# Decoder layer on one core: softplus taken batch by batch, bias products over 192 of 256 keys, two subtractions on GpSimd

**Profiler page.** The page is one execution under the profiler, slowest core; times in us unless marked ns, Lnnn a source line. Parts: engine busy times, 40 slices in busy tenths (PEclk is TensorE's granted clock), DMA queues, the critical chain, the costliest instruction groups (busy, mean ns, idle before and its releaser), DMA issues.

```text
span 495.0 us, 8238 instructions
## 1 busy us (share of the span) xinstructions
PE 443.0 (89%) x2779; PEld 222.4 (45%) x2780; DVE 323.5 (65%) x621; ACT 199.4 (40%) x392; POOL 222.6 (45%) x239
## 2 busy tenths in 40 slices
PE   5899958976999999999999998878899999999993
PEld 3455213322344444444444443533446666666652
DVE  2597888999987788877887766467303333343344
ACT  2556407544554575645855567111011111221120
POOL 2000119978886789855998489000450111111001
PEclk9999966999999999999999999979799999999998
DMA  8799961262192623933454210493110000000000
GB/s 229 131 241 149 268 223 44 86 108 85 45 150 87 105 88 100 221 109 101 157 171 170 65 45 1 163 361 114 35 51 0 11 15 8 11 11 11 12 1 8
DMA packets 39367, 49.39 MB, mean 100 GB/s; under 512 B 4664, under 2 KB 32673, under 8 KB 39334
## 3 DMA queue, kind: packets, MB, share of 16 engines
q1 hardware_dynamic: 36322, 46.65, 35.8%
q0 software_dynamic: 1056, 2.10, 1.4%
q10 hardware_dynamic: 1956, 0.21, 0.4%
HBM read 40.72 MB, written 8.91 MB: 100 GB/s over the span
## 4 chain that ended last, share of the span: by engine, by line
PE 65%; DVE 20%; issue 7%; DMA 3%; POOL 3%; ACT 1%; POOLq 0%; SPq 0%; DVEq 0%
PE ps L1086 14%; PE ps L841 8%; PE ps L1102 8%; PE ps L872 6%; PE ps L868 6%; DVE arena L1381 4%; PE ps L914 4%; DVE arena L1397 4%; PE ps L901 4%; DVE arena L1440 3%; PE ps L741 3%; PE ps L1094 2%; DMA arena<-arena 2%; PE ps L754 1%; PE ps L953 1%
## 5 line engine op out<-in xcount | busy, mean ns | idle before, releaser
L1262 ACT ACTIVATE arena<-ps 128x512 f32<-128x512 f32 x128 | 76.1, 595 | 98.0 <-PE ps L901 97.8
L1397 DVE TENSOR_REDUCE arena<-ps 128x2 f32<-128x512 f32 x128 | 86.6, 685 | 26.6 <-PE ps L872 24.4
L619 POOL TENSOR_TENSOR arena<-arena 128x512 f32<-128x512 f32 x60 | 76.8, 1280 | 38.2 <-DVE arena L1440 38.2
L613 POOL TENSOR_TENSOR arena<-arena 128x512 f32<-128x512 f32 x64 | 90.2, 1411 | 0.3
L1086 PE MATMUL ps<-arena 128*128 x176 | 77.5, 593 | 0.6 <-ACT arena L1288 0.6
L1440 DVE TENSOR_TENSOR_SCAN arena<-ps,arena 128x512 f32<-128x512 f32 x60 | 72.8, 1213 | 2.3 <-ACT ps L1225 1.2
L841 PE MATMUL ps<-arena,identf 128*128 128x512 f32 x128 | 67.6, 617 | 0.0
L1225 ACT ACTIVATE ps<-arena 128x255 f32<-128x255 f32 x128 | 60.4, 473 | 11.3 <-DVEq L1567 11.3
L868 PE MATMUL ps<-arena 48*128 48x256 bf16 x256 | 50.5, 278 | 14.6 <-ACT arena L1262 4.4
L1665 DVE TENSOR_TENSOR arena<-arena,ps 128x1024 f32<-128x1024 f32 x11 | 13.4, 1221 | 66.1 <-ACT arena L1292 51.5
L872 PE MATMUL ps<-hank_hi,flip 128*128 128x512 f16 x128 | 51.0, 398 | 0.0
(11 more groups left out here) (200 smaller groups left out, 534.6 us busy)
## 6 DMA issues: line engine op xcount, KB each, us to landing
arena<-bc_d SPq DMA_DIRECT2D x32, 512.0 KB, 4.1
arena<-in_L_ffn_Wg SPq DMA_DIRECT2D x8, 512.0 KB, 5.6
arena<-in_L_ffn_Wu SPq DMA_DIRECT2D x8, 512.0 KB, 6.0
arena<-in_L_ffn_Wd SPq DMA_DIRECT2D x4, 1024.0 KB, 11.4
arena<-kp_d SPq DMA_DIRECT2D x8, 384.0 KB, 7.9
arena<-qp_d SPq DMA_DIRECT2D x8, 384.0 KB, 10.0
qp_d<-arena SPq DMA_DIRECT2D x4, 384.0 KB, 10.1
kp_d<-arena SPq DMA_DIRECT2D x4, 384.0 KB, 9.8
```

The source lines that it names most:

```text
L613: g.tensor_tensor(dBu[m % 3], dtu[:, :, b * SEQ:(b + 1) * SEQ], over_k(bcr[c % BC_RING][:, m % 2, 0, :]), ALU.mult).then_inc(dbu_ready, 1)
L619: g.tensor_tensor(h, h, over_k(bcr[m // 2 % BC_RING][:, m % 2, 1, :]), ALU.mult).then_inc(hc_ready, 1)
L1262: A(prob[2 * (slot % 2) + kt][:, pr * HALF:(pr + 1) * HALF], ps[:, 2 + n % 2, :], ACT.Exp).then_inc(p_ready, 1)
L1397: v.tensor_reduce(negm[b % 2][:, qt, 2 * pair:2 * pair + 2], ps[:, bank, :].rearrange("p (h k) -> p h k", h=2), axis=AX.X, op=ALU.max).the ...
```

**Starting point.**

| stretch of the span, us | what runs | length | PE busy | DVE busy | POOL busy | granted clock |
|---|---|---|---|---|---|---|
| 63 to 74 | end of the first softplus | 11.0 | 6.33 | 9.95 | 1.00 | 0.66 |
| 74 to 88 | states 0 to 3 | 14.0 | 12.07 | 11.34 | 13.84 | 0.72 |
| 88 to 130 | states 4 to 13, second softplus | 42.0 | 33.60 | 40.87 | 34.00 | 1.00 |
| 150 to 188 | most of batch 1 | 38.0 | 36.46 | 29.91 | 29.73 | 1.00 |
| 188 to 246 | most of batch 2 | 58.0 | 55.84 | 46.49 | 44.07 | 1.00 |
| 246 to 306 | rest of the loop | 60.0 | 56.38 | 44.59 | 48.41 | 1.00 |
| 306 to 366 | tail of the loop, routing | 60.0 | 51.14 | 30.96 | 14.92 | 0.85 to 0.90 |
| 366 to 495 | experts | 129.0 | 119.42 | 47.76 | 15.27 | 0.99 |

**Reference program.**

```python
# attention: the bias depends on key - query, clipped at +-63
rel = jnp.clip(pos[None, :] - pos[:, None] + 63, 0, 126)
scores = jnp.einsum('bhqd,bhkd->bhqk', q, k) / sqrt(8) + rel_pos[rel].mean(axis=-1)
x = layernorm(x + (softmax(scores) @ v) @ wo.T)
# state-space layer, 16 states, 256 channels
dt = softplus(dt_low @ dt_proj_w + dt_proj_b)
state = state * exp(dt * A) + (dt * u) * B_t        # over 256 steps
y = (sum over states of state * C_t) + D * u
x = layernorm(x + y * silu(x))
# one of four experts for each token
x = layernorm(x + top_w * (silu(x @ Wg[e]) * (x @ Wu[e])) @ Wd[e])
```

**Change tried.** Softplus is done for one batch of 256 tokens at a time, in steps of 512 elements instead of 1,024: batch 0 before the first state, batches 1, 2 and 3 as one step in each of the states 0 to 29. The bias product of A covers the 192 keys in which the bias of a query tile varies, that of B three instead of four blocks of 64 queries; the constant beyond is subtracted from the band beforehand. The third parts of the second half of q and k are formed on GpSimd. The product that only keeps TensorE busy has 384 columns instead of 512, and the early weight loads start two slots later.

```diff
+BAND = P + QB
-        hank_hi = sb("hank_hi", [P, KT, SEQ], F16)
+        hank_hi = sb("hank_hi", [P, KT, BAND], F16)
...
+        SOFT_STEPS = len(LOG1P) + 1
...
+        def far_a(qt):
+            return hankel[:, qt, SEQ - 1:SEQ] if qt == 0 else hankel[:, qt, 0:1]
+        def far_b(qt):
+            return hankel2[:, SEQ // QB - 1, SEQ - 1:SEQ] if qt == 0 else hankel2[:, 0, 0:1]
...
-                if slot == 2 * QUADS:
+                if slot == 2 * QUADS + 2:
                     sp.wait_ge(dtu_ready, BATCH)
...
-                if b >= 2 and qd % 2 == 0 and early:
+                if slot >= 2 * QUADS + 2 and qd % 2 == 0 and early:
                     load_gate_up(*early.pop(0))
...
             def weigh_input(b):
-                pool.wait_ge(dt_ready, b // 2 + 1)
+                pool.wait_ge(dt_ready, b + 1)
...
+            for n in range(2):
+                pool.wait_ge(part_ready[n][1], 2)
+                g.tensor_tensor(parts[n][2][:, :, HALF:TOK], rest[n], parts[n][1][:, :, HALF:TOK],
+                                ALU.subtract).then_inc(part_ready[n][2], 1)
             weigh_input(0)
             pool.wait_ge(scan_in, 1)
             inject(0)
             inject(1)
-            weigh_input(1)
...
-                if m in (STATES + 6, STATES + 9):
-                    weigh_input(2 + (m > STATES + 6))
+                if m % SOFT_STEPS == 2 and 0 < m // SOFT_STEPS < BATCH:
+                    weigh_input(m // SOFT_STEPS)
...
             def keep_warm(count, bank=7):
                 for _ in range(count):
-                    mm(ps[:, bank, :], flip[:, :], hank_hi[:, :, :].rearrange("p q k -> p (q k)"), start=True,
+                    mm(ps[:, bank, 0:KT * BAND], flip[:, :], hank_hi[:, :, :].rearrange("p q k -> p (q k)"), start=True,
                        stop=True)
...
             def bias_a(bank, b, pair, qt):
-                mm(ps[:, bank, :].rearrange("p (h k) -> p h k", h=2), flip[:, :],
-                   hank_hi[:, qt:qt + 1, :].broadcast_to([P, 2, SEQ]), start=False, stop=True,
+                mm(ps[:, bank, :].rearrange("p (h k) -> p h k", h=2)[:, :, QB * qt:QB * qt + BAND], flip[:, :],
+                   hank_hi[:, qt:qt + 1, :].broadcast_to([P, 2, BAND]), start=False, stop=True,
                    skip_group_check=True).then_inc(turned, 1)
...
-                for c in range(SEQ // QB):
+                for c in range(kt, kt + BAND // QB):
                     last = mm(view[:, :, c * QB:(c + 1) * QB],
...
-            def softplus(hf, step):
+            def softplus(b, step):
-                poly, e = ta[:, :, half(hf)], spt[:, :, half(hf)]
+                cols = slice(b * SEQ, (b + 1) * SEQ)
+                poly, e = ta[:, :, cols], spt[:, :, cols]
...
-            v.tensor_copy(hank_hi[:, :, :], hankel)
-            link(v.tensor_copy(hank2[:, :, :], hankel2))
-            link(v.tensor_tensor(hank2[QB:P, :, :], hankel2[QB:P, :, :], hank2[QB:P, :, :], ALU.subtract))
+            for qt in range(KT):
+                v.tensor_scalar(hank_hi[:, qt, :], hankel[:, qt, QB * qt:QB * qt + BAND], far_a(qt), None, ALU.subtract)
+            for qt in range(KT):
+                two = slice(2 * (1 - qt), 2 * (1 - qt) + 2)
+                link(v.tensor_scalar(hank2[:, two, :], hankel2[:, two, :], far_b(qt), None, ALU.subtract))
+            for qt in range(KT):
+                two = slice(2 * (1 - qt), 2 * (1 - qt) + 2)
+                link(v.scalar_tensor_tensor(out=hank2[QB:P, two, :], in0=hankel2[QB:P, two, :], scalar=far_b(qt)[QB:P, :],
+                                            in1=hank2[QB:P, two, :], op0=ALU.subtract, op1=ALU.subtract))
...
-            chores = [lambda n=n: third_part(n, 1) for n in range(2)] + [lambda k=k: put_u(k, 1) for k in range(KT)] + \
-                     [lambda step=step: softplus(0, step) for step in range(len(LOG1P) + 1)]
+            chores = [lambda k=k: put_u(k, 1) for k in range(KT)] + \
+                     [lambda step=step: softplus(0, step) for step in range(SOFT_STEPS)]
...
                         if i % 2 == 0:
                             scan(m)
-                        elif b == 0 and 2 <= qd <= 6:
-                            softplus(1, 2 * (qd - 2) + i // 2)
+                        elif m < SOFT_STEPS * (BATCH - 1):
+                            softplus(1 + m // SOFT_STEPS, m % SOFT_STEPS)
```

More of the change, by code:

```diff
@@ L1349, in leave, with third_part @@
                                            op1=ALU.subtract).then_inc(dve_evac, 1)
-            def third_part(n, hf):
-                dve.wait_ge(part_ready[n][1], hf + 1)
-                v.tensor_tensor(parts[n][2][:, :, half(hf)], rest[n], parts[n][1][:, :, half(hf)],
+            def third_part(n):
+                dve.wait_ge(part_ready[n][1], 1)
+                v.tensor_tensor(parts[n][2][:, :, half(0)], rest[n], parts[n][1][:, :, half(0)],
                                 ALU.subtract).then_inc(part_ready[n][2], 1)
@@ L1372, in put_u @@
                                        op0=ALU.add, op1=ALU.mult).then_inc(u_ready, 1)
-            def softplus(hf, step):
-                poly, e = ta[:, :, half(hf)], spt[:, :, half(hf)]
+            def softplus(b, step):
+                cols = slice(b * SEQ, (b + 1) * SEQ)
+                poly, e = ta[:, :, cols], spt[:, :, cols]
                 if step == 0:
-                    dve.wait_ge(sp_exp, hf + 1)
+                    dve.wait_ge(sp_exp, b // 2 + 1)
                     link(v.tensor_scalar_mul(poly, e, LOG1P[-1]))
@@ L1383, in softplus @@
                 else:
-                    link(v.tensor_tensor(dts[:, :, half(hf)], dts[:, :, half(hf)], poly, ALU.add))
+                    link(v.tensor_tensor(dts[:, :, cols], dts[:, :, cols], poly, ALU.add))
                     dve.sem_inc(dt_ready, 1)
@@ L1408, in _ @@
             v.tensor_copy(xpT, bank[:, DM:DM + KT * XR].rearrange("p (k r) -> p k r", k=KT)).then_inc(dve_evac, 1)
-            third_part(0, 0)
+            third_part(0)
             dve.wait_ge(ld_ssm, N_SSM)
@@ L1413, in _ @@
             conv(0, 0)
-            third_part(1, 0)
+            third_part(1)
             conv(1, 0)
```

**Forecast.** It took softplus, then transfers, to bound the start, VectorE batch 0 and, newly, batch 1, and TensorE batches 2 and 3. Terms -4 -3 +3 -5.5 gave about -9: 489 us, range 484 to 495.

**Effect.** Run time went up by 1.2%.

The changed kernel takes 504.28 us (median of 11 runs; the kernel before 497.87 beside it): the ratio is 1.012, with a 95% interval of 1.0084 to 1.0156. One of its 11 runs took 612.64 us at a granted clock of 0.65 and is left out of the ratio as slow. The kernel is slower, where -9 us was forecast. The profiled execution took 505.63 us, its span is 503.9 us; that is 8.6 us more than the profiled execution of before.

A forecast was written before the change was run, and what follows sets the result against it.

The forecast's parts named there:

- the 0.95 assumed: States 0 to 29: each carries one softplus step of 512 elements, taken to last about 0.95 us on VectorE.
- Start of the loop, forecast -4 us: Before state 0: VectorE done near 68, but scores released only at 70.03 when transfers drained; about 4 us won, not 7.
- the term that took the third parts for work merely lifted off VectorE: Before state 0: half the softplus elements and two third parts gone from VectorE, which should be done near 68.
- Batch 0, forecast -3 us: First 16 states: VectorE sets the pace, some 3.5 us a state against 60 us in all before; 3 won.
- The term that was mis-sized: Batch 0: a softplus step of 1.85 us becomes about 0.95 with 512 elements, giving some 3.5 us a state.
- Batch 1, forecast +3 us: Batch 1 waited for TensorE; VectorE's 29.91 us grow by 0.95 a state and become the limit, about 3 lost.
- The step of reasoning that failed: Batch 1: TensorE busy 36.46 of 38 us, VectorE 29.91; steps cost time once VectorE becomes the limit, about 3 us.
- Batches 2 and 3, forecast -5.5 us: TensorE busy 55.84 of 58 us; narrower bias products save 0.11 us twice a state over 32 states, partly held by GpSimd.
- After the loop, forecast 0: After the last state: expert tiles and routing stay, so the sum has no term for them.
- The strongest case against the forecast: Whole kernel: dearer steps in batch 1, start kept at 74, lower clock after the loop; 501 us, slower given 0.05.
- the higher price beside GpSimd: In the slower case: 30 steps each pay more beside GpSimd, so batch 1 costs 8 us instead of 3.

**Why the prediction was wrong.**

The main cause of the slowdown: the ten softplus steps that stood beside states 4 to 13 became thirty, sixteen in batch 0 and fourteen in batch 1, and beside GpSimd's products such a step takes 1.39 us (the median) instead of the 0.95 assumed; in batch 1, where VectorE had seemed to have time for most of them, the fourteen steps cost 12.9 us (66.7 us with them, 53.9 with them left out). That is more than everything the rest of the change won: with the softplus of before put back the kernel took 0.9933 of the time before, with the new softplus alone 1.0133, with both 1.012.

Point by point, by the profiled executions:

1. *Start of the loop, forecast -4 us, measured -0.9.* The forecast let VectorE finish softplus near 68 us, with half the elements and without the two third parts, and the transfers set the start near 70. For softplus and the transfers this was right: with the new softplus alone in the kernel before, VectorE was done at 68.6 us and state 0 began 2.5 us earlier than before, at 73.11. What failed is the term that took the third parts for work merely lifted off VectorE. GpSimd needs 4.69 us for both (from 52.64 on); beside them a softplus step took 1.28 us instead of 0.68, TensorE idled 0.94 us for a maximum, and its granted clock fell to about half. These are the stretches from 53 to 60 us (length, busy time of PE, PEld, DVE, ACT and POOL, granted clock, share of the transfers, GB/s) of the kernel before, the changed kernel, and the changed kernel with the third parts alone put back on VectorE:

```profile
53.00:60.00 7.00, 6.98 (x26) 2.04 (x25) 5.47 (x9) 3.00 (x4) 0.00 (x0) 1.00 1.09 294
53.00:60.00 7.00, 6.38 (x14) 1.26 (x14) 3.90 (x6) 0.59 (x1) 4.34 (x2) 0.55 1.12 245
53.00:60.00 7.00, 6.82 (x26) 1.91 (x24) 5.23 (x10) 3.12 (x7) 0.00 (x0) 0.98 1.12 239
```

   So the clock fell with the third parts on GpSimd; the narrower products, which the third kernel has too, do not bring it down by themselves. The other kernels that were run agree: 0.51 to 0.55 with the third parts on GpSimd, 1.00 in the one without. TensorE's slower products gave the maxima their data late, and in the changed kernel VectorE finished at 71.9 us. With the third parts back it finished at 66.4 and state 0 began at 73.2; the total did not improve (505.6 us). By which of these waits GpSimd's work brings the clock down was not taken apart.

2. *Batch 0, forecast -3 us, measured +1.0.* The term that was mis-sized is the price of a step. The forecast halved 1.85 us with the elements, and so reckoned some 3.5 us for each of 16 states, against 60 us before (its own figures give 4 us won, not 3). The rows say otherwise: 1,024 elements take 1.21 alone and 1.92 beside GpSimd, 512 take 0.68 and 1.39, and a state takes 3.75 us. The surcharge of 0.7 us is a wait for the GpSimd operation that is running, and it is paid by each instruction. The two numbers that show it for the long step stood in the trace before the change (L1381 is the step; L619, GpSimd's weighing, and L613, its product for the next scan, run beside the second one, nothing on GpSimd beside the first):

```profile
63.36 1.21 DVE L1381 SCALAR_TENSOR_TENSOR arena<-arena 128x1024 f32<-128x1024 f32 x1
...
96.65 1.27 POOL L619 TENSOR_TENSOR arena<-arena 128x512 f32<-128x512 f32 x1 [0.80 <-DVE arena L1440]
97.07 1.92 DVE L1381 SCALAR_TENSOR_TENSOR arena<-arena 128x1024 f32<-128x1024 f32 x1
97.88 2.24 POOL L613 TENSOR_TENSOR arena<-arena 128x512 f32<-128x512 f32 x1
```

   That the wait is real, and not a price of the step itself, was shown by moving the same instructions: directly behind the scan, ahead of GpSimd's weighing, a step took 0.67 us, batch 0 took 52.97 us instead of 61.04, and the kernel 493.56 us. Directly ahead of the scan, where it mostly comes near the end of the weighing, the median step took 0.80, and the kernel 497.43.

   The Trainium skill, "SBUF — State Buffer", section "Who interferes with whom", states that a VectorE instruction with two inputs in SBUF contends with a GpSimd instruction that reads SBUF, that the shared access is an exclusive lock, so that the order of issue decides who blocks, and that a VectorE instruction with at most one SBUF input in its plain mode does not contend. This case's trace agrees: the step, with two such inputs, waits, GpSimd's next product takes 1.71 us instead of 1.27 in turn, and the row maxima, which read PSUM, take 0.66 to 0.69 us beside GpSimd. The spans fit a full wait to within some 0.15 us: the step ends 0.54 us after the weighing and takes 0.68 alone.

3. *Batch 1, forecast +3 us, measured +11.1.* The step of reasoning that failed is that idle time of VectorE is free time. VectorE was busy 29.91 of 38 us there, so the forecast let each state absorb most of a step of 0.95 us until VectorE was full and became the limit. Instead most of a step's length went on the path: with steps of 1.39 us (the median) batch 1 was 12.9 us longer than with the fourteen steps left out, for 16.1 us of added VectorE time; with the steps moved directly behind the scans, at mostly 0.67 us, it was 10.3 us longer, for 10.8. VectorE never filled up: it idled 8.9 us of the batch without steps and still 5.7 with them. The price plays the smaller part: fourteen steps at 0.95 would have added 13.3 us, 2.8 less than the 16.1 measured. VectorE and TensorE hand the two banks of A's scores to each other: TensorE can form the next scores only when a maximum has freed a bank, and VectorE waits for those scores. This is one such round in the kernel after (L1410 is a row maximum, L1394 a softplus step, L881 the product for scores of A, L854 the adding up of states):

```profile
170.07 0.66 DVE L1410 TENSOR_REDUCE arena<-ps 128x2 f32<-128x512 f32 x1
170.65 1.39 DVE L1394 SCALAR_TENSOR_TENSOR arena<-arena 128x512 f32<-128x512 f32 x1
170.99 0.27 PE L881 MATMUL ps<-arena 48*128 48x256 bf16 x1 [1.19 <-DVE arena L1410]
...
171.66 1.08 PE L854 MATMUL ps<-arena,identf 128*128 128x512 f32 x2
...
172.57 0.68 DVE L1410 TENSOR_REDUCE arena<-ps 128x2 f32<-128x512 f32 x1
172.72 0.28 PE L881 MATMUL ps<-arena 48*128 48x256 bf16 x1
```

   TensorE idles 1.19 us until a maximum frees its bank, and VectorE's next maximum, whose scores were there at 171.66, waits for the step and two small operations of the attention's tail. The granted clock over the batch was 0.92, with the steps left out 1.00. What of the 12.9 us is the steps' own length and what is the lower clock that came with them was not taken apart, and the two banks as the reason are read from such rounds: no kernel with a third bank was run.

4. *Batches 2 and 3, forecast -5.5 us, measured -4.0.* The forecast took 0.11 us off each pair of bias products, twice a state. That size was right: 0.34 us instead of 0.45. Some of the gain was lost where another engine sets the pace. Near the end of batch 2 the chain of waits in the kernel after runs over GpSimd (L623 and L629, its product for the next scan and its weighing), up to the gating (L664, L665) that TensorE waits for:

```profile
251.20 1.28 POOL arena L623
252.48 1.23 POOL arena L629
253.71 1.23 POOL arena L664
...
255.01 1.27 POOL arena L665
...
256.33 0.66 PE ps L976 x4
```

   In the kernel before only the last of these products stood on the chain there; so a faster TensorE waits for GpSimd at that point, and between the scans of states 46 and 47 0.7 us of the gain were given back (5.30 us in place of 4.62). With the new softplus alone, and so with the wide products, it stayed at 4.62.

5. *After the loop, forecast 0, measured +1.8.* From the scan of state 62 to the end of the span the kernel before took 190.3 us and the changed one 192.0. This goes with the narrower products and not with softplus or the third parts: with the new softplus alone, where the loop ends as late, it took 190.4; with the softplus of before put back 192.2, with the third parts back on VectorE 192.1. Of the 1.8 us, 1.2 fall between the scans of states 62 and 63 (4.82 us in place of 3.60): TensorE waits 1.43 us for GpSimd's gating there instead of 1.18, and its granted clock in the 15 us from the scan of state 62 on is 0.89 instead of 1.00. That is not all of it: with the steps moved directly behind the scans the clock stayed at 1.00 there and only 0.1 us was lost between these two scans, but 192.5 us was still taken to the end. The keep-busy products come only later, and what their thinner form contributes to the rest was not tried.

The strongest case against the forecast named two of these causes, the higher price beside GpSimd and batch 1, at 501 us, and gave a slower kernel 5 chances in 100. It took both for tails of the distribution. The first was a fact in the rows.

**What to carry to other kernels.**

When an operation takes longer beside another engine than alone, compare the two durations before scaling by size: a surcharge that is a wait for the other engine's running operation is paid once for each instruction, so splitting the work multiplies it, and moving the instruction to where the other engine is still waiting for its data avoids it. Where two engines hand a few buffers to each other, idle time on either is not free: work added between two hand-overs lengthens the round by up to its full length, so ask which wait ends last in the round, not how full the engine is.

**What the runs showed of the hardware that was not expected.**

A VectorE operation that waits goes in ahead of the GpSimd operation that is next: after the wait GpSimd's next product took 1.71 or 1.72 us instead of 1.27, in both places in which the step waited. So the price of a step was 0.67, 0.80 or 1.39 us, by its arrival 0.17 us ahead of GpSimd's operation, 0.25 us ahead of its end, or 0.42 us after its start. And work moved from VectorE to GpSimd lowered the granted clock of TensorE, which had no part in it: from 53 to 60 us, ahead of the loop, the clock was 1.00 in the kernel before, 0.55 in the changed one, and 0.98 with the two subtractions alone put back on VectorE.
